# Attention with the keys on the partitions instead of the queries, and the biases folded into the weights

## What was changed

The attention's chunk becomes 512 keys (on the partitions, four tiles of 128) by 256 queries. The keys are multiplied by the weights once, in the second stage, and kept on chip, split; the transposed tokens go to DRAM and come back as the queries. p has the keys on the partitions as it stands, and no transposes of it are made. Its maximum now runs over partitions: VectorE keeps an elementwise maximum of the scores of a block, which TensorE transposes once per 256 queries, and the exponent's shift comes back as a row that GpSimd subtracts from each chunk. GpSimd also makes the low part of p. The sum of p comes from a column of ones beside the values. The first feature of the normalised tokens is replaced by 1 and the weights of the others are reduced by its column, so that the biases are rows of the weights. Exp and value matmuls run ten and eleven chunks behind the scores, and the loops of this stage are unrolled.

```diff
+NB = S // GW
+KPC = 4
+CPB = NT // KPC
+NS = NB * CPB
+RING = 12
+EXP_LAG = 10
+SHIFT_LAG = 9
+PV_LAG = 11
+VW = D + 2
...
+                    def keys(f, par):
+                        after(pe, k_lo_done, f)
+                        for half in range(KD):
+                            n = 0
+                            for k in range(KD):
+                                hi, lo = (a[:, k, half * P:(half + 1) * P] for a in (a_hi, a_lo))
+                                for left, right in passes(hi, lo, st_hi[:, par, k, :], st_lo[:, par, k, :]):
+                                    mm = nc.tensor.matmul(ps_k[:, half, :], left, right, start=n == 0, stop=n == 3 * KD - 1)
+                                    n += 1
+                        mm.then_inc(k_ready, 1)
...
+                    def less_first(full, raw, col):
+                        for k in range(KD):
+                            nc.vector.tensor_scalar(full[:, k, 1:], raw[:, k, 1:], raw[:, k, 0:1], None, ALU.subtract)
+                        return nc.vector.tensor_copy(full[:, :, 0:1], cols_sb[:, :, col:col + 1])
...
+                    def score(s, tiles):
+                        j, c, buf = s // CPB, s % CPB, s % 2
+                        for kt in tiles:
+                            key = slice((c * KPC + kt) * P, (c * KPC + kt + 1) * P)
+                            n = 0
+                            for k in range(KD):
+                                for left, right in passes(k_hi[:, k, key], k_lo[:, k, key],
+                                                          xq_hi[:, j % 2, k, :], xq_lo[:, j % 2, k, :]):
+                                    mm = nc.tensor.matmul(ps_s[:, buf, kt, :], left, right, start=n == 0, stop=n == 3 * KD - 1)
+                                    n += 1
                         return mm
+
+                    def weigh(s):
+                        j, c, buf = s // CPB, s % CPB, s % 2
+                        for q in range(GT):
+                            if c == 0:
+                                after(pe, att_done, GT * (j - 1) + q + 1)
+                            o = ps_o[:, q]
+                            row = slice(q * P, (q + 1) * P)
+                            for kt in range(KPC):
+                                v = vals[:, c * KPC + kt, :]
+                                hi, lo = p_hi[:, buf, kt, row], p_lo[:, buf, kt, row]
+                                begin, end = c == 0 and kt == 0, c == CPB - 1 and kt == KPC - 1
+                                nc.tensor.matmul(o[:, 0:VW], hi, v[:, 0:VW], start=begin, stop=False, skip_group_check=True)
+                                nc.tensor.matmul(o[:, 0:D], hi, v[:, VW:VW + D], start=False, stop=False, skip_group_check=True)
+                                mm = nc.tensor.matmul(o[:, 0:VW], lo, v[:, 0:VW], start=False, stop=end, skip_group_check=True)
                         mm.then_inc(pv_done, 1)
+
+                    pe.wait_ge(ones_set, 1)
+                    for s in range(NS + PV_LAG):
+                        j, c = s // CPB, s % CPB
+                        if s < NS:
+                            if c == 0:
+                                pe.wait_ge(xq_loaded[j % 2], 32 * (j // 2 + 1))
+                            if j == 0:
+                                pe.wait_ge(k_lo_done, 2 * (c + 1))
+                            if s == 0:
+                                pe.wait_ge(ex_used, NG * GT * NE)
+                            if s == 1:
+                                pe.wait_ge(v_lo, NG)
+                            after(pe, b_done, s - 1)
+                            score(s, (0, 1))
+                        if c == 0 and 0 < j <= NB:
+                            pe.wait_ge(folded, j)
+                            for q in range(GT):
+                                mm = nc.tensor.transpose(ps_m[:, 0, q * P:(q + 1) * P], zfold[:, q * P:(q + 1) * P], ident[:])
+                            mm.then_inc(zt_ready, 1)
+                        if s < NS:
+                            score(s, (2, 3)).then_inc(scores, 1)
+                        if s >= PV_LAG:
+                            pe.wait_ge(p_lo_done, s - PV_LAG + 1)
+                            weigh(s - PV_LAG)
+                        if c == 0 and 0 < j <= NB:
+                            pe.wait_ge(wide_done, j)
+                            after(pe, top_done, j - 1)
+                            for q in range(GT):
+                                mm = nc.tensor.transpose(ps_m[:, 1, q * P:(q + 1) * P], top_wide[:, q, :], ident[:])
+                            mm.then_inc(top_ready, 1)
...
+                    act.wait_ge(g_ready, NG)
+                    for s in range(NS + EXP_LAG):
+                        j, c, buf, e = s // CPB, s % CPB, s % 2, s - EXP_LAG
+                        if s < NS:
+                            act.wait_ge(scores, s + 1)
+                            after(act, b_done, s - 1)
+                            nc.scalar.activation(th[:, buf], ps_s[:, buf], ACT.Tanh, scale=0.5).then_inc(th_done, 1)
+                        if c == 0 and 0 < j <= NB:
+                            act.wait_ge(max_done, j)
+                            after(act, top_ready, j - 1)
+                            nc.scalar.copy(top_wide[:], row_max[:].broadcast_to([P, GT, P])).then_inc(wide_done, 1)
+                        if e >= 0:
+                            act.wait_ge(d_done, e + 1)
+                            nc.scalar.activation(ring[:, e % RING], ring[:, e % RING], ACT.Exp, scale=0.1).then_inc(exp_done, 1)
+                        if e >= 0:
+                            act.wait_ge(exp_done, e + 1)
+                            after(act, pv_done, e - 1)
+                            nc.scalar.copy(p_hi[:, e % 2], ring[:, e % RING]).then_inc(p_hi_done, 1)
+                        if s < NS:
+                            act.wait_ge(c_done, s + 1)
+                            act.wait_ge(a_done, s + 1)
+                            nc.scalar.activation(ps_s[:, buf], ps_s[:, buf], ACT.Tanh).then_inc(tz_done, 1)
+                        if c == 0 and 0 < j <= NB:
+                            act.wait_ge(top_ready, j)
+                            after(act, d_done, CPB * (j - 2))
+                            nc.scalar.copy(top_z[:, (j - 1) % 2, 0, :], ps_m[:, 1, :]).then_inc(top_done, 1)
...
+                    def outputs(j):
+                        dve.wait_ge(pv_done, CPB * (j + 1))
+                        nc.vector.reciprocal(rinv[:], ps_o[:, :, D:D + 1]).then_inc(rinv_done, 1)
+                        dve.wait_ge(rinv_done, j + 1)
+                        for q in range(GT):
+                            i = GT * j + q
+                            dve.wait_ge(xg_loaded[i % 2], 32 * (i // 2 + 1))
+                            after(dve, y_ready, i - 1)
+                            nc.vector.scalar_tensor_tensor(att[:, q], ps_o[:, q, 0:D], rinv[:, q], g_in3[:, q],
+                                                           ALU.mult, ALU.mult).then_inc(att_done, 1)
+
+                    for s in range(NS + PV_LAG + 1):
+                        j, c, buf = s // CPB, s % CPB, s % 2
+                        if s > PV_LAG and (s - PV_LAG) % CPB == 0:
+                            outputs((s - PV_LAG) // CPB - 1)
+                        if s < NS:
+                            dve.wait_ge(th_done, s + 1)
+                            if c == 0:
+                                after(dve, folded, j)
+                                nc.vector.tensor_scalar(zmax[:], ps_s[:, buf], 0.0, None, ALU.max).then_inc(c_done, 1)
+                            else:
+                                dve.wait_ge(c_done, s)
+                                nc.vector.scalar_tensor_tensor(zmax[:], ps_s[:, buf], 0.0, zmax[:], ALU.max, ALU.max
+                                                               ).then_inc(c_done, 1)
+                        if c == 0 and 0 < j <= NB:
+                            dve.wait_ge(zt_ready, j)
+                            after(dve, wide_done, j - 1)
+                            nc.vector.tensor_reduce(row_max[:], ps_m[:, 0].rearrange("p (q n) -> p q n", q=GT), AX.X, ALU.max
+                                                    ).then_inc(max_done, 1)
+                        if s < NS:
+                            nc.vector.scalar_tensor_tensor(th[:, buf], ps_s[:, buf], 0.0, th[:, buf], ALU.max, ALU.add
+                                                           ).then_inc(a_done, 1)
+                            if c == CPB - 1:
+                                dve.wait_ge(c_done, s + 1)
+                                after(dve, zt_ready, j)
+                                nc.vector.tensor_reduce(zfold[:], zmax[:].rearrange("p k q -> p q k"), AX.X, ALU.max
+                                                        ).then_inc(folded, 1)
+                            dve.wait_ge(tz_done, s + 1)
+                            after(dve, p_lo_done, s - RING + 1)
```

(171 more changed lines are left out.)

518 lines of the change are left out of this document (151 added, 367 removed).

## What the kernel has to compute

```python
xn = layernorm(x)
q, k, v = xn @ Wq.T + bq, xn @ Wk.T + bk, xn @ Wv.T + bv
qk = q @ k.T                                    # 4096 x 4096
theta = 0.5 + 0.2 * sigmoid(qk) + 0.15 * tanh(qk) + 0.1 * relu(qk)
s = softmax(theta) @ v @ Wo.T + bo
gates = softmax(xn @ gate_w.T + gate_b)         # 8 experts, top 2 kept, not renormalised
ffn = sum over the top 2 of gate * (xn @ expert_w[e].T + expert_b[e])
out = x + s * silu(ffn)
```

## The kernel as it stood

| | us |
|---|---|
| time, median of 3 runs | 1112.32 (1112.0 to 1112.54) |
| span of the profiled execution | 1110.2 |
| TensorE busy (matmul) | 1081.8 |
| TensorE weight loads, beside the matmuls | 921.6 |
| VectorE busy | 876.8 |
| ScalarE busy | 644.6 |
| GpSimd busy | 104.0 |

### Profiler output for the unedited kernel

How to read it: one execution, slowest core, us unless ns; L and a number is a source line. 1 busy time by engine, 2 the same in 40 slices (tenths; PEclk the granted TensorE clock), 3 DMA queues, 4 the chain that set the end, 5 groups by cost and what they waited for, 6 DMA issues and landing times.

```text
span 1110.2 us, 18144 instructions
## 1 busy us (share of the span) xinstructions
PE 1081.8 (97%) x5932; PEld 921.6 (83%) x5932; DVE 876.8 (79%) x1641; ACT 644.6 (58%) x951; POOL 104.0 (9%) x161
## 2 busy tenths in 40 slices
PE   5999999998999999999999999999999999999997
PEld 4778888886888888888888888888888888888886
DVE  6878888879887877778777878778887777877883
ACT  3122222216666676766676666676667666676663
POOL 3120000000010000000000000000001010000001
PEclk9999999999999999999999999999999999999999
DMA  8011111000000000000000000000000000000000
GB/s 285 19 39 38 38 38 38 29 20 29 1 15 15 29 14 14 14 15 14 14 14 14 14 14 14 14 14 14 14 14 14 14 17 16 23 14 14 15 15 10
DMA packets 28139, 28.13 MB, mean 25 GB/s; under 512 B 2747, under 2 KB 27860, under 8 KB 27860
## 3 DMA queue, kind: packets, MB, share of 16 engines
q1 hardware_dynamic: 26752, 26.75, 7.6%
q10 hardware_dynamic: 1364, 1.08, 0.3%
HBM read 19.44 MB, written 8.39 MB: 25 GB/s over the span
## 4 chain that ended last, share of the span: by engine, by line
issue 76%; PE 17%; POOL 4%; DVE 2%; DMA 1%; POOLq 0%; ACT 0%; SPq 0%; DVEq 0%; ACTq 0%
PE ps_e L523 13%; PE ps_v L497 2%; POOL att L1061 1%; POOL att L1058 1%; POOL g_sb L1064 1%; PE ps_x L185 1%; DMA wk_sb<-in_wk 1%; DVE stats L267 0%; PE ps_a L323 0%; DVE acc L693 0%; PE ps_y L512 0%; PE ps_v L505 0%; PE ps_b L323 0%; DVE eb_rows L403 0%; DVE st_lo L197 0%
## 5 line engine op out<-in xcount | busy, mean ns | idle before, releaser
L897 PE MATMUL ps_o<-vals,p_hi 128*128 128x512 f32 x1024 | 379.7, 405 | 3.2 <-DVE p_lo L989 3.1
L899 PE MATMUL ps_o<-vals,p_lo 128*128 128x256 f32 x1024 | 286.0, 279 | 0.0
L1005 DVE SCALAR_TENSOR_TENSOR th<-ps_s,r_cur,th 128x1024 f32<-128x1024 f32 x128 | 164.3, 1284 | 100.6 <-ACT tz L980 100.6
L940 ACT CAST p_hi<-ps_t 128x512 fp32r<-128x512 f32 x256 | 148.5, 588 | 138.2 <-PE ps_o L899 131.6
L897 PEld LDWEIGHTS ps_o<-vals,p_hi 128*128 128x128 f32 x1024 | 192.4, 188 | 42.8 <-DVE p_lo L989 4.6
L989 DVE TENSOR_TENSOR p_lo<-ps_t,p_hi 128x512 fp32r<-128x512 f32 x256 | 176.9, 691 | 63.6 <-ACT p_hi L940 62.7
L870 PE MATMUL ps_s<-xn_hi,q_hi 128*128 128x512 f32 x512 | 201.3, 393 | 4.1 <-DVE th L1005 4.1
L870 PE MATMUL ps_s<-xn_hi,q_lo 128*128 128x512 f32 x512 | 201.9, 394 | 0.0
L870 PE MATMUL ps_s<-xn_lo,q_hi 128*128 128x512 f32 x512 | 201.2, 393 | 0.0
L978 ACT ACTIVATE th<-ps_s,r_cur 128x1024 f32<-128x1024 f32 x128 | 142.8, 1116 | 96.7 <-PE ps_s L870 96.7
L899 PEld LDWEIGHTS ps_o<-vals,p_lo 128*128 128x128 f32 x1024 | 193.4, 189 | 4.8
(11 more groups left out here) (148 smaller groups left out, 1010.3 us busy)
## 6 DMA issues: line engine op xcount, KB each, us to landing
silu_gate_scratch<-g_sb SPq DMA_DIRECT2D x16, 256.0 KB, 2.2
x_in<-in_x SPq DMA_DIRECT2D x32, 128.0 KB, 2.1
g_in<-silu_gate_scratch SPq DMA_DIRECT2D x32, 128.0 KB, 2.1
out_y<-g_sb SPq DMA_DIRECT2D x32, 128.0 KB, 1.7
x_in<-in_x SPq DMA_DIRECT2D x14, 256.0 KB, 2.8
x_all<-in_x SPq DMA_DIRECT2D x3, 1024.0 KB, 14.5
ew<-in_expert_t SPq DMA_DIRECT2D x2, 1024.0 KB, 9.4
x_all<-in_x ACTq DMA_DIRECT2D x1, 1024.0 KB, 6.5
```

The lines of the kernel that those rows point to most:

```text
L897: nc.tensor.matmul(o[:], hi, vals[:, key_tile, :], start=first and b == 0, stop=False, skip_group_check=True)
L899: mm = nc.tensor.matmul(o[:, 0:D], lo, vals[:, key_tile, 0:D], start=False, stop=end, skip_group_check=True)
L940: nc.scalar.copy(p_hi[:, half], ps_t[:, half]).then_inc(hi_done, 1)
L1005: nc.vector.scalar_tensor_tensor(th[:, k % 2], ps_s[:, k % 2], r_cur[:, par, 2:3], th[:, k % 2], ALU.max, ALU.add).then_inc(a_done, 1)
```

## A guess before measuring

TensorE bounds the kernel before; afterwards a round through ScalarE, GpSimd and TensorE, 6.2 us a chunk with additions. Attention gains 30, work ahead adds 17: 1112 - 30 + 17 = 1099, with slack 1096 us; range 1055 to 1138.

## Timing with the edit

New time over old: 1.0316, so slower.

The changed kernel takes 1147.86 us (median of 4 runs, 1146.36 to 1148.82), the kernel before 1112.28 us (4 runs). The ratio is 1.0316 with a 95% interval of 1.0301 to 1.033: it is slower by 35.6 us. The profiled execution spans 1145.8 us, against 1110.2 before.

The account below looks back on a forecast made before the run.

Parts of the forecast that it names:

- the draining: End of the attention: the last 11 chunks, bound by GpSimd at 4.85 us each, take 53 us.
- the sum for the attention: Whole attention after the change: filling 57, 117 chunks 725, draining 53, end 3, together 838 us, a gain of 30.
- the price of GpSimd: GpSimd's pass over 128x1024 in the attention takes 2.38 us; GpSimd alone needs 4.8 us a chunk and only just fits.
- The rival in which the kernel gets slower: GpSimd takes 2.9 us for 1024 elements and is saturated; a chunk costs 6.6, the kernel 1140 us; slower had chance 0.25.
- The term for a chunk, 6.2: Each of 117 attention chunks takes 6.2 us: the round's 5.85 with additions for the shift and the output division.
- The round from scores over tanh, exp and GpSimd's pass to the value matmuls: Cycle in the attention closing every second chunk: 11.7 us over two chunks, 5.85 us each.
- the output division: Once in eight chunks it holds the value matmuls, adding 1.25 us.
- ScalarE's part: Once in eight chunks the shift's maximum, its widening and its transposes sit in ScalarE's order, adding 2 us.
- The base: Attention of the kernel before: 128 chunks taken as some 868 us of the 1112.
- The price of a chunk: A chunk of 1024 keys by 128 queries in the kernel before costs 6.5 us on TensorE.
- Ahead of the attention: Stages before the attention: 13 us more in 16 groups of tokens and 4 more in the setup.
- 3 of slack: A little slack in the shift's round, taking the forecast from 1099 to 1096 us.

## Review

### Why the prediction was wrong

It forecast 1096 us, faster, in a range of 1055 to 1138. The kernel took 1147.86, slower than before by 35.6.

**The main cause.** The new way of making the exponent's shift and the low part of p costs 85.4 us, nearly all that the transposes' leaving gave. With both left out the kernel took 1062.5 us, 50 less than the kernel before, and a chunk 5.79 us instead of 6.46: the transposes of p did leave TensorE's work. But the maximum over the keys now runs over partitions, so that it has to be folded, transposed, reduced, widened, transposed again and copied back, in the order of VectorE, TensorE and ScalarE; with that work alone left out the kernel took 1095.4 us, 52.5 less. GpSimd's pass for the low part, 2.39 us, stands between exp and value matmuls; with it alone left out the kernel took 1103.0 us, 44.9 less, 28.5 of them in the chunks and 16.5 in the draining, the time behind the last scores. In the traces the 35.6 us add up so: with both left out the 128 chunks gain 85.7 (827.4 to 741.7 us); shift and low part take back 65.5 of it in the chunks and add 19.2 to the draining; the draining is 6.6 longer even without them; and 30 are lost ahead of the attention.

**The step that failed** is the sum for the attention. It was put at 838 us against 868 before, a gain of 30. Measured it is 861.7 against 856.1, a loss of 5.6, and 13 more us than forecast came ahead of it. The terms follow.

**Right: the price of GpSimd.** A pass over 128x1024 was put at 2.38 us, read from the setup's pass of that size, and measured as 2.40 and 2.39. The rival in which the kernel gets slower took 2.9 us and a saturated GpSimd for it and gave 1140 us, but from 400 to 1000 us GpSimd was busy 461 of 600 us. The kernel came out slower by other terms.

**Right in its sum, in part by luck: the draining.** Eleven chunks at GpSimd's pace of 4.85 us were put at 53 us, with 3 for the end; 54.5 were measured. GpSimd's passes do follow each other almost without a gap there, a pair every 4.67 us, but they end 46.3 us after the last join, and the end takes 8.1. The failure was not to set the draining beside what the kernel before pays. There it takes 28.7 us, with only six chunks left at about 3.7 us each.

**The term for a chunk, 6.2, was too small.** From the twelfth chunk on it took 6.37 ((1091.35 - 345.9) / 117), 20 us in all. The round from scores over tanh, exp and GpSimd's pass to the value matmuls, put at 5.85 us a chunk, was seen rightly: with the shift's work alone left out a chunk took 5.90, and 5.97 from the twelfth on, where the sum has 6.0 with the output division's share. (Its arithmetic is loose: the passes it lists for two chunks add up to 11.4 us and not 11.7, and with both additions it comes to 6.26 and not 6.2.) Of the shift's own work it counted only ScalarE's part, +2 us in eight chunks. The fold, a reduction of 1.95 us over a reordered view on VectorE, was left out: it holds up the join of that chunk, and TensorE waits 1.1 us for it once in every eight. The shift's work cost 3.3 us per block of eight chunks when it alone was left out. This is the mis-sized term of the chunk. The output division was put at 1.25 us per block; TensorE waits 0.8 for it.

**The base was too high.** The attention before was put at 868 us; from its first join to the end it is 856. The price of a chunk was right (6.5 against 6.46), but 128 of them are 832, and the other 36 had no row behind them; 28.7 are the draining. The forecast gain of 30 us was taken from this base, so that 12 us of the gain never existed.

**Ahead of the attention, 17 us were forecast and 30 came.** The groups of tokens behind the first cost 9.9 us (13 forecast for all sixteen), but the setup with the first group costs 10.8 (4 forecast), and the hand-over to the attention 9.4, which was not in the sum. In the setup the small loads of the gate weights, needed to fold the biases in, land at 26.9 us, close to the end of the 8.4 MB that the setup loads. Without the added broadcast of a megabyte they landed 3.4 us earlier and the second stage ended 4.4 us earlier; the other 6 us of the setup were not isolated. At the hand-over the first queries now come from DRAM, and SyncE issues their load behind the last gate store: TensorE stands still for 7.2 us, and its clock has fallen when it goes on (granted 0.50 from 277.7 to 282.5 us, against 1.00 from 260 to 272). Issuing the load ahead of that store took 7.8 us off that gap.

```profile
277.76 0.55 PE L748 MATMUL ps_s<-xq_hi,k_hi 128*128 128x256 f32 x1 [7.17 <-DMA xq_lo<-xn_t_scratch]
278.11 0.42 PE L748 MATMUL ps_s<-xq_lo,k_hi 128*128 128x256 f32 x1
278.32 0.41 PE L748 MATMUL ps_s<-xq_hi,k_lo 128*128 128x256 f32 x1
278.54 0.41 PE L748 MATMUL ps_s<-xq_hi,k_hi 128*128 128x256 f32 x1
```

(Timeline of TensorE in the changed kernel; start us, duration us, idle before. From the second on the matmuls follow each other by 0.21 us and not 0.12: the lower of the clock's two levels, 1.2 GHz.)

The misses add up: 12 for the base, 20 and 5 for the chunks (the first eleven took 61.8 us, not 57; what the 5 are was not isolated), 13 ahead of the attention, 3 of slack that I had subtracted, less 1.5 in the draining: 51.5 of the 52 us by which the forecast missed.

### What to carry to other kernels

Work taken off the bounding engine is worth only the distance to the next cycle, and that cycle is estimated by adding one round through all engines, divided by the number of buffers in flight, with every instruction that stands in the order of its engines, those of every eighth chunk too. A shift that is known only at the end of a block makes the pipeline as deep as the block, and such a pipeline is paid twice, in filling and draining, at the pace of engines that have no TensorE work to hide behind; set both beside what the kernel before pays. When a value that was kept on chip comes from DRAM, look where its load stands in the queue at the hand-over between stages.

### What the runs showed of the hardware

- VectorE and GpSimd hold each other up when both of VectorE's operands are in SBUF: with the draining's low parts moved to VectorE, its passes over 128x1024 took 2.12 us instead of 1.23, and GpSimd's 3.05 instead of 2.39. With one operand in PSUM they do not: VectorE's passes over scores take 1.22 us while GpSimd is busy 77% of the time, and 1.21 to 1.23 in the first chunks, where GpSimd stands still. The Trainium skill, SBUF — State Buffer, section "Who interferes with whom", says that a VectorE instruction with two SBUF inputs contends with a GpSimd instruction that reads SBUF, and one with at most one SBUF input does not; the runs agree. In its section "Summary: rules for kernel authors" it says that of such a pair the second one to issue is fully blocked until the first finishes. The trace agrees here too. VectorE's pass at 1111.73, 0.04 us behind the start of GpSimd's, takes 3.43 us. ScalarE's exp shows when each GpSimd pass is done (1114.10, 1117.43, 1120.77), and VectorE's passes end 1.05 to 1.06 us behind these stamps. The GpSimd pass that starts while VectorE's is under way takes 3.33 us, about one pass of each: passes that follow each other on one engine start 1.14 us apart on VectorE and 2.33 on GpSimd.

```profile
1111.69 12.39 POOL L891 TENSOR_TENSOR ring<-ring,top_z 128x1024 f32<-128x1024 f32 x4
1111.73 3.43 DVE L851 TENSOR_TENSOR p_lo<-ring,p_hi 128x1024 fp32r<-128x1024 f32 x1 [1.29 <-ACT p_hi L819]
...
1114.10 1.06 ACT L815 ACTIVATE ring<-ring 128x1024 f32<-128x1024 f32 x1 [2.46 <-POOL ring L891]
...
1117.43 1.06 ACT L815 ACTIVATE ring<-ring 128x1024 f32<-128x1024 f32 x1 [1.19 <-POOL ring L891]
...
1120.77 1.06 ACT L815 ACTIVATE ring<-ring 128x1024 f32<-128x1024 f32 x1 [1.20 <-POOL ring L891]
```

- ScalarE's passes over 128x1024 were shorter than before: tanh without a per-partition bias 1.03 and 1.01 us instead of 1.12 and 1.11 with one, exp without bias and sum 1.05 instead of 1.15. Bias, sum and place changed together, and which of them it is was not tried.
- A load of 4 KB took 23.8 us from issue to landing while 8.4 MB went through the same DMA engines in the first 30 us (279 GB/s); with the order exchanged a megabyte of x took 18.4 instead of 6.5.
- VectorE's maximum over a reordered view of 128x1024 took 1.95 us, against 1.21 for the row maximum of the kernel before.
